# A selective-scan block in one kernel: softplus as one ScalarE function, and the first scans of a half moved among the last products of y

## The diff under test

- Softplus is one ScalarE activation, from the PSUM tile of `dt_proj` straight into `dt`, with the bias in it. The abs, relu, exp, 1 + e and log operations, `lost` and the sum in `drive` go; `drive` keeps the product that makes `dtx`. The activation ahead of the stage that stood there as an Exp is a Softplus.
- The decays of the first two blocks stand ahead of the first tanh of the half; the other two stand between the tanhs of the next feed-forward slices.
- In the second half the scans of state 0 stand among the four `finish_y`, each after the one of its block, and `drive(1, 0..2)` takes the places of `lost`.
- The B row of state 0 of the second half is loaded when the first half's last input is made (`("N",)`), ahead of the loads of z. The dt rows go to DRAM before the B rows.
- Loops that the sync engine ran as hardware loops are written out.

```diff
-           ... ("B", 15), ("d", 0, 0), ("d", 1, 0), ("W",), ("back",), ("G", 1),
+           ... ("B", 15), ("d", 0, 0), ("d", 1, 0), ("W",), ("N",), ("back",),
+           ("G", 1),
...
-                sp.wait_ge(s_bc, b + 1)
-                sp.dma_start(ss_rows[b, R:R + NS, :], ssB).then_inc(s_bst, 16)
                 sp.wait_ge(s_tact, t_use(b, TB + 2) + 2)
                 for c in range(HALVES):
                     sp.dma_start(ss_rows[b, 0:R, c * CH:(c + 1) * CH], ssT[c]).then_inc(s_bst, 16)
+                sp.wait_ge(s_bc, b + 1)
+                sp.dma_start(ss_rows[b, R:R + NS, :], ssB).then_inc(s_bst, 16)
...
-                    load_b(0, 0)
+                    if h == 0:
+                        load_b(0, 0)
...
+                        elif what[0] == "N":
+                            if h + 1 < HALVES:
+                                load_b(0, 0, h + 1)
...
-                    if h == 0:
...
-                        pool.tensor_scalar(w, e, 1.0, None, ALU.add).then_inc(s_e1, 1)
...
-                act.activation(rs[:, 0:1], mv[:, 0:1, 1], ACT.Exp, scale=-1.0).then_inc(s_past, 1)
+                act.activation(rs[:, 0:1], mv[:, 0:1, 1], ACT.Softplus).then_inc(s_past, 1)
...
+                    def softplus(h, i):
+
+                        act.wait_ge(s_dtp, blk(b, h, i) + 1)
+                        act.activation(dt[:, i, :], psA[:, i % 2, :], ACT.Softplus,
+                                       bias=cc[:, h * DH + i, DTB:DTB + 1]).then_inc(s_dt, 1)
...
                     if h == 0:
-                        for t in range(2):
-                            act.wait_ge(s_ths[t], th_stored(b, h, t, -1))
-                        for i in range(2):
-                            relu_abs(0, i)
-                        exp_abs(0, 0)
-                        one_plus(0, 0)
-                        exp_abs(0, 1)
-                        for i in range(2, DH):
-                            relu_abs(0, i)
-                            exp_abs(0, i)
-                            one_plus(0, i)
-                        ahead(0)
-                    act.wait_ge(s_dtr, blk(b, h, DH))
-                    for i in range(DH):
-                        log(h, i)
+                        for i in range(DH):
+                            softplus(0, i)
+                    act.wait_ge(s_dt, blk(b, h, DH))
+                    decay(0, 0)
+                    decay(0, 1)
                     if h:
                         tanh_late(h - 1, "d", JD - 1, 0)
-                        for t in range(2):
-                            act.wait_ge(s_ths[t], th_stored(b, h, t, -1))
-                        ahead(0)
-                    for i in range(DH):
-                        act.wait_ge(s_dt, blk(b, h, i) + 1)
-                        decay(0, i)
-                        if i == 1:
-                            ahead(1)
+                    for t in range(2):
+                        act.wait_ge(s_ths[t], th_stored(b, h, t, -1))
+                    ahead(0)
+                    decay(0, 2)
+                    ahead(1)
+                    decay(0, 3)
                     ahead(2)
                     decay(1, 0)
...
+                        i = p - (QUARTERS - DH)
+                        if h + 1 < HALVES and i >= 0:
+                            softplus(h + 1, i)
...
-                            pe.wait_ge(s_dtr, blk(b, h, i - 1))
+                            pe.wait_ge(s_dt, blk(b, h, i - 1))
...
-                    def drive(i):
-                        k = blk(b, h, i)
-                        dve.wait_ge(s_rl, k + 1)
-                        dve.wait_ge(s_ln, k + 1)
-                        dve.tensor_tensor(dt[:, i, :], log_tile(h, i), dt[:, i, :], ALU.add).then_inc(s_dt, 1)
-                        dve.wait_ge(s_dt, k + 1)
+                    def drive(h, i):
+                        if b and h == 0 and i == 0:
+                            dve.wait_ge(s_o, b * TB)
+                        dve.wait_ge(s_dt, blk(b, h, i) + 1)
                         dve.tensor_tensor(dtx[:, i, :], dt[:, i, :], xc[:, h * DH + i, :], ALU.mult).then_inc(s_dtx, 1)
...
                     if h == 0:
-                        relu(0)
-                        relu(1)
                         dve.wait_ge(s_bt, b + 1)
                         dve.tensor_copy(ssB, psT_row[0:NS, :]).then_inc(s_bc, 1)
-                        lost(0, 0)
-                        lost(0, 1)
-                        lost(0, 2)
+                        for i in range(DH):
+                            drive(0, i)
                         silu_gate(0, 0)
-                        lost(0, 3)
...
                         hidden(0, 0)
-                        drive(0)
-                        drive(1)
                         scan(0, 0, 0)
-                        drive(2)
                         scan(0, 0, 1)
                         silu_gate(1, 1)
-                        drive(3)
                         scan(0, 0, 2)
                         hidden(1, 1)
                         scan(0, 0, 3)
                         silu_gate(2, 0)
                     else:
                         finish_y(0)
-                        lost(1, 3)
+                        drive(1, 3)
+                        scan(0, 0, 0)
                         finish_y(1)
+                        silu_late(0, "d", JD - 1, 0)
+                        scan(0, 0, 1)
                         finish_y(2)
-                        silu_late(0, "d", JD - 1, 0)
+                        scan(0, 0, 2)
                         finish_y(3)
-                        drive(0)
                         silu_gate(0, 0)
-                        drive(1)
-                        scan(0, 0, 0)
+                        scan(0, 0, 3)
                         hidden(0, 0)
-                        drive(2)
-                        scan(0, 0, 1)
                         silu_gate(1, 1)
-                        drive(3)
-                        scan(0, 0, 2)
                         hidden(1, 1)
-                        scan(0, 0, 3)
                         silu_gate(2, 0)
...
                         if h + 1 < HALVES and n == NS - 1 and q > 0:
-                            lost(h + 1, q - 1)
+                            drive(h + 1, q - 1)
```

More of the change, by code:

```diff
@@ L91 @@
            ("B", 12), ("z", 1, 0), ("Z", 3), ("z", 1, 1), ("z", 2, 0), ("B", 13), ("z", 2, 1), ("z", 3, 0),
-           ("B", 14), ("z", 3, 1), ("G", 0), ("w",), ("B", 15), ("d", 0, 0), ("d", 1, 0), ("W",), ("back",), ("G", 1),
+           ("B", 14), ("z", 3, 1), ("G", 0), ("w",), ("B", 15), ("d", 0, 0), ("d", 1, 0), ("W",), ("N",), ("back",),
+           ("G", 1),
            ("d", 2, 0), ("d", 3, 0)]
@@ L204, in build @@
         wdt1 = [w_ts[c * R:(c + 1) * R, dt_slot, CH:CH + DH * P] for c in range(HALVES)]
-        yc_pairs = [yc[:, g, 0:2, :].rearrange("p a c -> p (a c)") for g in range(2)]
         psA = ctx.enter_context(nc.psum_tensor("psA", [P, 2, L], F32))
@@ L269, in build @@
         s_dtp = sem("s_dtp")
[L270 to L276, removed]
         s_dt = sem("s_dt")
@@ L385, in th_stored @@
             return 16 * ((b * HALVES + h) * TH_TURNS[t] + n + 2)
[L387 to L394, removed]
         def blk(b, h, i):
@@ L493, in _, with load_b @@
                 for h in range(HALVES):
-                    def load_b(n, t):
+                    def load_b(n, t, h=h):
                         sp.wait_ge(s_u, unit(b, h, n, 0) + 4)
@@ L514, in store @@
                         sp.dma_start(place, th_tiles[t]).then_inc(s_ths[t], 16)
-                    load_b(0, 0)
+                    if h == 0:
+                        load_b(0, 0)
                     for n in range(2, FILL):
                         load_g(n, w_half(h, n), w_half(h, n) % 2)
-                    with sp.Fori(0, LATE // 2) as g:
-                        for t in range(2):
-                            load_g(2 * g + (FILL + t), 2 * g + (w_half(h, FILL) + t), (w_half(h, FILL) + t) % 2)
-                            load_b(2 * g + (1 + t), 1 - t)
+                    for n in range(LATE):
+                        load_g(n + FILL, w_half(h, n + FILL), w_half(h, n + FILL) % 2)
+                        load_b(n + 1, (n + 1) % 2)
                     for what in SP_LATE:
@@ L577, in _ @@
                     load_w_in(b + 1, 1)
-                with sp.Fori(0, TB) as tb:
+                for tb in range(TB):
                     sp.wait_ge(s_o, b * TB + tb + 1)
-                    sp.dma_start(out[b, bass.ts(tb, P), :], xt[:, tb, :]).then_inc(s_out, 16)
+                    sp.dma_start(out[b, tb * P:(tb + 1) * P, :], xt[:, tb, :]).then_inc(s_out, 16)
             sp.wait_ge(s_out, NB * TB * 16 + 16)
@@ L705, in _ @@
                 for h in range(HALVES):
-                    def relu_abs(h, i):
-                        k = blk(b, h, i)
[L709 to L742, removed]
+                    def softplus(h, i):
+                        act.wait_ge(s_dtp, blk(b, h, i) + 1)
```

(4 more changed lines are left out.)

## What the kernel has to compute

```python
proj = hidden_states @ in_proj_w
x, z = jnp.split(proj, 2, axis=-1)
...                                        # x: causal conv of 4 taps, silu -> xc
ssm_p = jnp.einsum('bdl,ed->ble', xc, x_proj_w)
dt_r = rmsnorm(ssm_p[..., :R], dt_ln_w)    # R = 32
Bm = rmsnorm(ssm_p[..., R:R + N], B_ln_w)  # N = 16
Cm = rmsnorm(ssm_p[..., R + N:], C_ln_w)
dt = jnp.einsum('blr,dr->bdl', dt_r, dt_proj_w)
dt = jax.nn.softplus(dt + dt_bias[None, :, None])
A = -jnp.exp(A_log)
# scan: h = exp(dt * A) * h + dt * B * xc;  y = sum over n of h * C
y = (ys + D_param[None, :, None] * xc) * jax.nn.silu(z)
return jnp.einsum('bdl,hd->blh', y, out_proj_w)
```

## The kernel as it stood

| | before |
|---|---|
| median of 3 runs | 1224.86 us (1221.33 to 1229.4) |
| fastest of the 3 runs / span of the profiled execution | 1221.33 us / 1221.3 us |
| TensorE busy | 1133.4 us (93%) |
| VectorE busy | 1010.6 us (83%) |
| GpSimd busy | 738.5 us (60%) |
| ScalarE busy | 699.4 us (57%) |
| VectorE scans, x256 | 580.0 us, 2281 ns each |
| GpSimd inputs, x256 | 642.6 us, 2557 ns each |

### Profiler output for the unedited kernel

The page is one execution under the profiler, slowest core; times in us unless marked ns, Lnnn a source line. Parts: engine busy times, 40 slices in busy tenths (PEclk is TensorE's granted clock), DMA queues, the critical chain, the costliest instruction groups (busy, mean ns, idle before and its releaser), DMA issues. The chain is left out here.

```text
span 1221.3 us, 13007 instructions
## 1 busy us (share of the span) xinstructions
PE 1133.4 (93%) x4430; PEld 599.7 (49%) x4430; DVE 1010.6 (83%) x841; ACT 699.4 (57%) x872; POOL 738.5 (60%) x408
## 2 busy tenths in 40 slices
PE   6997699999989999999999869999999899999998
PEld 3442355555544555555443325555554355555543
DVE  4897999999799999985324499999988999999630
ACT  3226577787756777760022376777767477777300
POOL 2001489999417999980400037999980699999311
PEclk9998799999999999999999889999999999999999
DMA  8563159999913999988411122999994279998841
GB/s 257 183 229 115 40 159 234 213 240 249 226 43 106 232 222 224 250 179 291 170 43 34 35 75 76 235 219 221 251 212 133 90 183 220 217 249 199 241 181 43
DMA packets 61780, 214.28 MB, mean 175 GB/s; under 512 B 6666, under 2 KB 6794, under 8 KB 61204
## 3 DMA queue, kind: packets, MB, share of 16 engines
q0 software_dynamic: 16128, 88.09, 36.7%
q1 hardware_dynamic: 44004, 119.70, 29.0%
q10 hardware_dynamic: 1584, 5.68, 1.2%
HBM read 102.52 MB, written 22.85 MB: 103 GB/s over the span
## 5 line engine op out<-in xcount | busy, mean ns | idle before, releaser
L605 POOL TENSOR_TENSOR ub<-dtx,bn 128x1024 f32<-128x1024 f32 x256 | 642.6, 2557 | 154.2 <-DMA bn<-ss_rows_scratch 69.6
L1258 DVE TENSOR_TENSOR_SCAN hb<-psA,ub 128x1024 f32<-128x1024 f32 x256 | 580.0, 2281 | 9.8 <-POOL ub L605 4.3
L894 PE MATMUL psM<-xnT,w_ts 128*126 128x512 f32 x704 | 344.6, 620 | 34.8 <-DVE th L1109 28.3
L747 ACT ACTIVATE psA<-dt,cc 128x1024 f32<-128x1024 f32 x256 | 286.2, 1119 | 156.2 <-DVE hb L1258 115.0
L1002 PEld LDWEIGHTS psT<-ident,hb 128*128 128x128 f32 x2048 | 233.5, 141 | 180.0 <-issue 87.1
L1002 PE MATMUL psT<-ident,hb 128*128 128x128 f32 x2048 | 282.3, 276 | 16.8 <-DVE yT L1109 14.5
L768 ACT ACTIVATE yc<-psT,ssm 128x512 f32<-128x512 f32 x336 | 217.4, 678 | 52.4 <-PE psT L1002 51.4
L894 PEld LDWEIGHTS psM<-xnT,w_ts 128*126 128x126 f32 x704 | 126.9, 198 | 153.5 <-issue 142.5
L1024 PE MATMUL psM<-w_dn,hid 126*128 126x512 f32 x352 | 164.0, 594 | 0.0
L1109 DVE SCALAR_TENSOR_TENSOR yT<-psT,ssm,yT 128x512 f32<-128x512 f32 x144 | 105.3, 737 | 27.3 <-PE psT L1002 26.0
L1014 PE MATMUL psM<-xnT,w_ts 128*128 128x512 f32 x256 | 120.0, 594 | 3.4 <-DMA w_ts<-w_in_dram 3.3
(11 more groups left out here) (99 smaller groups left out, 704.2 us busy)
## 6 DMA issues: line engine op xcount, KB each, us to landing
yT<-yc POOLq DMA_DIRECT2D x112, 768.0 KB, 8.5
bn<-ss_rows_scratch SPq DMA_DIRECT2D x64, 512.0 KB, 6.4
w_ts<-w_gu_scratch SPq DMA_DIRECT2D x44, 504.0 KB, 4.4
w_ts<-w_in_dram SPq DMA_DIRECT2D x32, 256.0 KB, 7.6
hb<-z_scratch SPq DMA_DIRECT2D x16, 512.0 KB, 8.6
w_gu_scratch<-hid ACTq DMA_DIRECT2D x11, 504.0 KB, 4.9
yT<-x_dram SPq DMA_DIRECT2D x8, 512.0 KB, 9.5
z_scratch<-th SPq DMA_DIRECT2D x16, 256.0 KB, 9.1
```

Of the source, the lines that this page charges most:

```text
L605: pool.tensor_tensor(ub[:, i % 2, :], dtx[:, i, :], bn[:, t, :], ALU.mult).then_inc(s_u, 1)
L747: act.activation(psA[:, i % 2, :], dt[:, i, :], ACT.Exp, scale=negA[:, h * DH + i, bass.ds(n, 1)]).then_inc(s_a, 1)
L894: mm = pe.matmul(psM[0:IM, gu, :], w_ts[:, t, at:at + IM], xnT[:, k, h * CH:(h + 1) * CH], start=(k == 0), stop=(k == HK - 1))
L1258: dve.tensor_tensor_scan(hb[:, t * DH + i, :], psA[:, i % 2, :], ub[:, i % 2, :], 0.0, ALU.mult, ALU.add).then_inc(s_scan, 1)
```

## Timing with the edit

The kernel now needs 1.6% less time.

The changed kernel takes 1203.22 us (median of 4 runs, 1200.15 to 1205.47) against 1223.26 us for the kernel before (median of 4 runs): the ratio is 0.984, 95% interval 0.980 to 0.987. The profiled execution took 1200.15 us, its span is 1198.3 us. VectorE's busy time fell from 1010.6 to 948.3 us and ScalarE's from 699.4 to 644.2; TensorE's went from 1133.4 to 1126.9.

What follows compares the result with a forecast made beforehand. The prediction took the dt chain to hold back the first scans at four starts, TensorE waiting behind it, and VectorE to pace the states loop; 28 us plus 12 us, 40 us off 1224.86, gave 1185 us, range 1170 to 1206.

Steps and rivals of the forecast that it cites:

- the first halves: First half, twice: first scan near 715, four scans and two matmul blocks end near 727.5; about 14 us saved each, 28 us.
- four softpluses of 1.1 us: Start of each first half: after the first dt tile at 702.25, these and four dtx products are over near 710.
- the B row near 712: Start of each first half: stored near 705, loaded from about 707.5, there 4.7 us later; it ends last.
- state 1 near 727.5: First half: four scans of 2.28 us, feed-forward steps and two matmul blocks end then; before, state 1's first scan was at 741.53.
- the last wait of this stretch: Start of each first half: the B row ends last, near 712; one input of 2.35 us puts the first scan at about 715.
- the two blocks of 16 products at 8.9 us each: First half, before state 1: two blocks of 16 matmuls, 8.9 us each, which no longer pause.
- the states loop keeps what its start gains: States loop: VectorE sets the pace, so a loop that starts earlier should end earlier by as much.
- The fear that transfers would pace it and give all back: States loop paced by transfers, not VectorE, gives back the start's gain: about 1226 us; chance 0.06 for within 1%.
- the second halves, forecast at 6 us gained each: Second half, twice: state 1 starts near 962 instead of 967.82; 6 us each time, 12 us.
- the term for the gate work behind the last closing: Second half: the last decay waits for the second tanh, which waits for the first gate product behind the last closing.
- the closings begin 2 us earlier: Second half: the first closing of y comes some 2 us before 932.80, since VectorE has less to do.
- state 1 near 962: Second half: after four closings, one dtx, four scans and the gate steps, state 1 starts then instead of at 967.82.

## Review

### Why the prediction was right on the direction and half of its size was not

**The main cause.** The time fell by 20 us (1223.26 to 1203.22) because softplus as one activation took away a long chain on ScalarE and VectorE. With softplus alone, or nearly (at the change of halves VectorE's order and the late B row as before; ScalarE's order, the places of the `dtx` products and the order of the stores changed), the kernel took 1186.16 us, 0.966 of before: 40 us or so by the medians, 35 by the two profiles, 30 of them in the two first halves.

The new order of VectorE in the second halves gave much of it back. With only that order undone the changed kernel took 1175.5 us instead of 1203.22. So the gain is softplus and the shorter start that it allows, some 10 us more come from the early B row (1186.16 to 1175.5; 4.2 and 6.0 us at the two changes of halves), and the scans among the closings of y cost about 28 us. In the changed kernel's own profile this is 29.4 us gained in the first halves and 11.5 lost at the two changes of halves. How much of the 30 us is ScalarE's new order (first decays ahead of the first tanh) was not taken apart.

**Right: the first halves.** I put 14 us on each: four softpluses of 1.1 us, the B row near 712, state 1 near 727.5 instead of 741.53. Measured from the first dt tile to state 1: 24.1 us instead of 39.3 in sequence 1, 25.5 instead of 39.8 in sequence 0, so 15.1 and 14.3. An activation of softplus takes 1.11 us on a tile of 128x1024, as its abs or relu did. The Trainium skill, "ScalarE: Activation LUTs", section "What ACT_TABLE_LOAD costs", has one rate for every function; by it a tile of 1024 whose bias is an operand with one value for each partition takes 1.13 us, an estimate, and the trace agrees with 1.11. I had the B row of state 0 as the last wait of this stretch, and that was only half right. The first scan waits for it (GpSimd's input at 702.23 is released by it), but by 0.74 us only; with every softplus done twice state 1 came 3.0 and 6.9 us later, since the tanh of the first gate was as close. And state 1 itself waits for its own row, which I had left out: with that row asked for early, in the kernel with the closings first, it came 22.5 and 22.4 us after the first dt tile instead of 25.3 and 24.1. I had priced the two blocks of 16 products at 8.9 us each, from rows behind a pause at a granted clock of 0.80; without the pause the 32 took 13.97 us. That error and the missing row went opposite ways.

**Right: the states loop keeps what its start gains.** It ran at 11.4 to 11.5 us a state before and after, with VectorE busy 98% (157.2 to 157.4 of 160 us). The fear that transfers would pace it and give all back did not come true.

**Wrong: the second halves, forecast at 6 us gained each and measured at 6.3 and 5.2 us lost.** The step that failed is the term for the gate work behind the last closing. I had the closings begin 2 us earlier, and they did (28.9 us after state 15 instead of 31.1). I had state 1 near 962, that is 31 us after the first closing; it came 42.4 us after it. I saw that the last decay waits for the second tanh and that one for the gate product. I had also named that the scans among the closings could delay the turning back of y and the first gate product, but only together with a loop paced by transfers, and in the sum that delay stood at nothing. I did not follow the chain to its end: with the scans among the closings the gate step of slice 0 stands behind all of it at 927.22, and then 21.8 us of work lie one behind another: gate product 3.7 us, tanh, decay, scan 2.3, `hidden(0)`, up product 5.4, the B row of state 1, whose request stands behind the weights that the up product frees, 4.3 us from request to first input, and that input.

Each link was broken by itself. With the last decay put ahead of the second tanh the kernel took 1193.15 us; with `hidden(0)` ahead of the last scan 1187.37 us, though that scan was as late as before, and the way from state 15 of the first half to state 1 of the second fell from 72.3 and 71.3 to 64.7 us. With the B row of state 1 early and nothing else, 1207.85 us, no gain: behind the up product state 1 came 2.7 and 2.1 us sooner, but the early input slowed the last closing of y and the up product came 1.1 and 2.7 us later. So the up product behind `hidden(0)` was the link that counted, and the row, the last one, is worth 2 to 3 us.

**What neither my sum nor this chain had: TensorE's pauses and its clock.** I reckoned what VectorE had to do and took TensorE as waiting behind it. But the stretch is TensorE's: from the first turning back of y to the first turn of the second half it has 29.5 us of work at full clock, and 30.2 us is what the stretch takes when the closings come first. In the changed kernel TensorE was idle for 9.9 us of 43.0. The granted clock was 1.00 with the closings first, which is the level of 2.4 GHz; in the changed kernel, from 936.4 to 941.8, behind a pause of 4.65 us, it was 0.68, part of the stretch at 1.2 GHz, and eight products that take 3.67 us at full clock took 5.4. Two scans before the closings that TensorE needs for its next turning back made it wait 3.4 us. Putting the second and third scan one closing later, with the last decay and `hidden(0)` early too, took 1188.39 us: that pause went to 1.2 us, and a new one of 3.2 us came before the gate product. One scan in a place where VectorE waited anyway, in the kernel with the closings first and the rows early, took 1171.22 us against 1170.31 without it, no difference beyond the noise.

**A smaller cost that the trace shows.** A closing's second operation takes 1.23 us alone and 2.12 us when it starts (913.99) during a GpSimd input (912.66 to 915.02): it ends 1.09 us after the input, as if it had begun then. The Trainium skill, "SBUF — State Buffer", section "SBUF: two separate sides", says that a VectorE operation with two SBUF inputs and a GpSimd operation that reads SBUF take a shared pair of ports exclusively and the later one waits; the trace agrees with this number. Two closings of four were hit (2.12 and 2.30 us), some 2 us in each change of halves. One more was hit in the run with the row of state 1 early, and TensorE's pause before the gate product grew from 1.6 to 2.7 us in sequence 0 and from 1.9 to 4.4 in sequence 1. Where one was hit in VectorE's own wait, in the kernel of 1171.22 us, nothing of it shows in the time. No run took this away alone, so its share of the loss is argued from the trace.

**What stays open.** Softplus and the early row were not tried in the kernel before, and the share of 28 us for the order is a difference of medians from two jobs (ratios 0.984 and 0.961); by the way from state 15 to state 1 alone it is 13.9 and 12.8 us, 26.6 in all. Single states of 13 to 18 us instead of 11.4 come and go in the later states of the loops; in some TensorE waited for the weights of z (4.2 us in the longest), in others GpSimd waited up to 3.3 us for a row of B, and why these transfers were late is open.

The kernel with the lowest median keeps softplus and the early row, puts the closings first again and asks for the B rows of states 0 and 1 together: 1170.31 us, 0.954 of before (0.949 to 0.959). There TensorE is busy for 69.3 of the 70 us around a change of halves, so little is left to win there by order.

### What to carry to other kernels

Before moving work of one engine forward, write down for every product of the busiest engine which operation of the moved engine releases it, and keep those operations first; scans and other long operations go only where their engine would wait. Follow a chain to the last request in a queue: what releases a buffer also releases its refill. Look also at what an earlier transfer lets another engine do at once, and what that runs into. And price a pause of TensorE twice, once for the pause and once for the products behind it.

### What the runs showed of the hardware that I had not expected

- Behind a pause of 4.65 us TensorE's granted clock was 0.68 for 5.4 us and eight products took 5.4 us instead of 3.67; behind a pause of 3.37 us (with `hidden(0)` moved) eight took 5.29 us. But behind one of 3.36 us, with only the row of state 1 early, the same eight took 3.60 at a granted clock of 1.00; there the clock was 0.69 only behind the next pause, of 4.41 us, and the next eight took 5.26. The same pause does not always cost the same.
- A VectorE operation on two SBUF tensors that starts during one of GpSimd's inputs ends about 1.1 us after that one: 2.12 us instead of 1.23.
- Softplus costs what the other activations here cost, 1.11 us on 128x1024 where the exp of a decay takes 1.12; the switch of tables to it and the one back to exp took 1.28 us each.
